# The rounding of the last feed-forward moved from VectorE to TensorE's accumulator, with GpSimd preparing its magnitudes

## The chip, the core and the metric

One Trainium2 chip, one of its cores. The metric is the device time of one execution in microseconds (us). The core's engines run side by side, each through its own list of instructions in order: TensorE (PE; PEld is its weight load), VectorE (DVE), ScalarE (ACT), GpSimd (POOL) and SyncE (SP), which here starts most of the transfers. Engines wait for one another by semaphores. SBUF is the on-chip memory, PSUM the memory that TensorE writes its sums into.

## What is computed

Four blocks of attention and feed-forward over a residual `x` of 64 x 64 rows of 128 numbers. The change is in the last feed-forward, which quantises its inputs and its hidden rows to four bits:

```
def fake_quant_nvfp4(x, global_scale):
    xb = x.reshape(sh[:-1] + (sh[-1] // BLOCK, BLOCK))          # BLOCK = 16
    amax = jnp.max(jnp.abs(xb), axis=-1, keepdims=True)
    sc = jnp.clip(amax / FP4_MAX * global_scale, 0.0, FP8_MAX)
    sc8 = sc.astype(jnp.float8_e4m3fn).astype(jnp.float32)
    dq = sc8 / global_scale
    safe_dq = jnp.where(dq == 0.0, 1.0, dq)
    a = jnp.clip(jnp.abs(xb) / safe_dq, 0.0, FP4_MAX)
    q = jnp.sign(xb) * _FP4_VALS[jnp.digitize(a, _FP4_MIDS)]    # 0, 0.5, 1, 1.5, 2, 3, 4, 6
    return (q * dq).reshape(sh)
...
gate_out = nvfp4_linear(x, gate_w, s_in[0])
up_out = nvfp4_linear(x, up_w, s_in[0])
hidden = jax.nn.silu(gate_out) * up_out
return nvfp4_linear(hidden, down_w, s_in_down[0])
```

A number is rounded to the four-bit grid by adding a large magnitude and taking it away again: with M = max(|r| * 2^22, 1.5 * 2^22), the f32 sum r + M keeps only the bits that the grid has, and (r + M) - M is the rounded quotient. A clamp to -6 ... 6 ends it.

## The kernel before

The rows are cut into 32 tiles of 128 rows (`T`), taken in 16 pairs (`IT`). All work is written out by hand, engine by engine; the order on each engine is the order in the text. The last feed-forward, `ffn3`, runs in steps `d` = 1 to 19 that `fp4_order` calls on every engine alike. In a step, pair `d` gets its gate and up products, pair `d - 1` is multiplied and measured, pair `d - 2` is rounded, pair `d - 3` is scaled, turned and multiplied by the down weights, and pair `d - 4` is added to `x` and stored.

For the hidden rows of one pair (128 x 1024, f32, two halves of 512, `HALVES`):
- VectorE, `measure_group`: gate times up (L1821), the largest magnitude of each block of 16 (L1824), then six operations on 128 x 64 (L1825 to L1830) that turn it into a scale and its reciprocal `inv`. Three of the small tiles (`top`, `magic`, `least`) lie in PSUM (`fp4_ps`), the others in SBUF (`fp4_s`, in the trace a part of `big`).
- GpSimd, `fp4_quotients`: rows times reciprocal, two halves, into `fp4_r` (L1278 through the helper `over_blocks`).
- ScalarE, `magnitudes`: |r| * 2^22 into `fp4_m` (L1015).
- VectorE, `round_group`: r + max(m, 1.5 * 2^22), two halves (L1849), max(m, 1.5 * 2^22) minus that (L1852), the clamp (L1853).
- GpSimd, `fp4_scaled`: the clamped numbers times the scale into `q_out` (L1278, 128 x 1024).
- TensorE: turns them (L897), ScalarE empties PSUM (L1199), TensorE multiplies by the down weights (L921), VectorE adds to `x` (L1859).

The last pair (`FP4_LAST`) has a version of its own, with the quotients on VectorE and the magnitudes in PSUM. For the first nine steps GpSimd also has the "side" work, the quantisation of the rows that enter this feed-forward, four tiles at a time: `side_scales`, `side_divided`, `side_lifted` (L1341, L1342), `side_rounded` (L1345, L1346), `side_scaled`; ScalarE and VectorE have small parts in it. It began in the attention stage before. TensorE turns its result (L638, `turn_quantised`) ahead of each pair's gate and up products (L908).

Of the kernel before, what the change touches and what calls it, by code (L numbers as in the profile page):

```python
# [55 lines left out]
def flamingo(nc, x_d, ctx_d, mask_d, gx_d, gf_d, attn_d, f0_d, moe_d, f2_d, f3_d, const_d, out_d):  # L56
# [108 lines left out]

    with ExitStack() as stack:
# [330 lines left out]
        def _(pe):  # L497
# [401 lines left out]

            def ffn3(d, px, h, ph, done):  # L900
                if px is not None:
                    pe.wait_ge(side_steps, SIDE_STEPS * (px * NS // SIDE + 1))
                    turn_quantised(1, px * XW, side_q)
                    for s in range(NS):
                        pe.wait_ge(xnT_ready[NS - 1], IT * FFN3 + px + 1)
                        pe.wait_ge(hid_ready[NS - 1], IT + px)
                        for n in range(2):
                            last = nc.tensor.matmul(lifts[:, s, :] if n else bank(s, 1), xqT[s], wT[:, 2 + n, :], start=True, stop=True,  # L908
                                                    skip_group_check=True)
                        last.then_inc(h_psum[s], 1)  # L910
# [1271 lines left out]
```

## Time and profile before

| | us |
|---|---|
| median of 3 runs | 1073.33 (1072.93 to 1074.2) |
| the profiled execution | 1076.13 |
| its span in the trace | 1074.3 |
| busy in the span: PE / DVE / ACT / POOL | 902.3 / 876.0 / 679.1 / 579.2 |

The page gives the busy time of each engine over the whole span, and then in 40 slices of 26.9 us. Those slices differ: through the attention stages TensorE is at 90% and more, and its granted clock (PEclk, 1.0 is 2.4 GHz and 0.5 is 1.2 GHz) is full; in the last five slices, which are the last feed-forward, it is busy 30 to 50% at half clock, and VectorE at 90% and more. So the stage has to be read by itself: a table of stretches, the timelines of single engines, and the groups of instructions by line. Lines that begin a timeline row are the start and the duration in us.

### The profile page before, as it was taken

How to read it: one execution, taken by the hardware profiler on the slowest of the kernel's cores; microseconds unless marked ns; L12 is line 12 of the kernel's file. 1: busy time of each engine (PE TensorE's matmuls, PEld its weight loads, DVE VectorE, ACT ScalarE, POOL GpSimd, SP SyncE). 2: the span in 40 equal slices, each digit the busy share in tenths (PEclk: the TensorE clock that was granted, in tenths of full speed). 3: DMA queues.
4: the chain of work that ended last, by engine and by line, in shares of the span. 5: the costliest groups of instructions: out<-in, count | busy, mean ns of one | idle time of the engine just before them, and what ended most of it. 6: DMA issues, size and time to landing. Idle time of an engine off the chain costs nothing.

```text
span 1074.3 us, 30007 instructions
## 1 busy us (share of the span) xinstructions
PE 902.3 (84%) x11481; PEld 695.2 (65%) x11481; DVE 876.0 (82%) x2284; ACT 679.1 (63%) x1740; POOL 579.2 (54%) x691
## 2 busy tenths in 40 slices
PE   8999999999999942899879999978989999634453
PEld 5888889978887731466547787854457777412232
DVE  6989988878899971557558989869978999799997
ACT  6888864377786620254537777768867888644553
POOL 6444402253367676213187777425563688667744
PEclk9999999999999966799979999989999999755555
DMA  8770000000000011456211111000000000000000
GB/s 215 154 277 3 2 2 2 2 2 3 2 23 27 27 43 54 141 150 186 74 37 31 29 29 30 12 1 2 2 2 2 3 2 2 2 5 16 15 20 26
DMA packets 60527, 44.43 MB, mean 41 GB/s; under 512 B 15196, under 2 KB 55781, under 8 KB 59366
## 3 DMA queue, kind: packets, MB, share of 16 engines
q1 hardware_dynamic: 55718, 34.09, 10.9%
q0 software_dynamic: 4096, 8.34, 2.7%
q8 instruction: 90, 1.47, 0.6%
q14 instruction: 47, 0.39, 0.1%
q10 hardware_dynamic: 576, 0.13, 0.1%
HBM read 23.73 MB, written 18.87 MB: 40 GB/s over the span
## 4 chain that ended last, share of the span: by engine, by line
PE 60%; DVE 22%; issue 6%; POOL 5%; ACT 3%; DVEq 2%; DMA 1%; POOLq 0%; SPq 0%; another core or an unknown queue 0%; ACTq 0%
PE ps L777 10%; PE ps L735 9%; PE ps L708 7%; PE ps L618 4%; PE ps L749 4%; DVE rowmax L1977 3%; PE ps L528 3%; PE ps L812 3%; PE ps L821 3%; PE ps L813 3%; PE ps L672 2%; DVE sm L1983 2%; PE ps L688 2%; PE ps L628 2%; DVE big L1849 2%
## 5 line engine op out<-in xcount | busy, mean ns | idle before, releaser
L1977 DVE TENSOR_REDUCE rowmax<-ps 128x16 f32<-128x1024 f32 x128 | 155.5, 1215 | 27.9 <-PE ps L708 26.6
L1084 ACT ACTIVATE pr<-ps 128x512 f32<-128x512 f32 x256 | 139.0, 595 | 56.9 <-PE ps L777 54.1
L1983 DVE TENSOR_TENSOR sm<-ps,rowmax 128x512 f32<-128x512 f32 x256 | 164.8, 685 | 3.4
L777 PE MATMUL ps<-cst,sm 128*128 128x128 f32 x1024 | 142.5, 279 | 15.9 <-DVE sm L1983 12.8
L735 PE MATMUL ps<-vbd,pr 128*64 128x18 f32 x4096 | 141.6, 212 | 0.4 <-ACT pr L1084 0.3
L735 PEld LDWEIGHTS ps<-vbd,pr 128*64 128x64 f32 x4096 | 133.9, 138 | 5.0 <-ACT pr L1084 1.2
L777 PEld LDWEIGHTS ps<-cst,sm 128*128 128x128 f32 x1024 | 111.8, 141 | 36.0 <-issue 25.6
L1407 POOL TENSOR_SCALAR xn<-x_sb,mv_all,rstd_all 128x128 f32<-128x128 f32 x122 | 98.6, 808 | 35.6 <-PE ps L672 28.2
L963 ACT ACTIVATE qbd<-ps,bqp,cst 128x128 f32<-128x128 f32 x256 | 104.9, 465 | 6.4 <-issue 2.0
L1248 POOL DMA_INDIRECT big<-expert_out,row_g x64 | 68.2, 1066 | 49.4 <-DMA expert_out<-xn_all 23.0
L1264 POOL DMA_INDIRECT slots<-xn_all,row_s x64 | 64.9, 1015 | 35.2 <-DVE sm L1983 15.8
L1240 POOL TENSOR_TENSOR rstd_all<-mv_all,cst 128x1 f32<-128x1 f32 x64 | 36.2, 567 | 78.0 <-DVE mv_all L1955 37.6
L908 PE MATMUL ps<-wT,xqT_both 128*128 128x512 bf16 x60 | 28.3, 627 | 56.0 <-ACT xqT_both L1049 53.9
L1021 ACT ACTIVATE vbd<-ps 64x128 f32<-64x128 f32 x192 | 53.3, 278 | 23.1 <-PE ps L528 14.8
L1254 POOL TENSOR_TENSOR rstd_all<-mv_all,cst 128x1 f32<-128x1 f32 x60 | 34.6, 577 | 61.6 <-DVE mv_all L1949 54.1
L1278 POOL TENSOR_TENSOR q_out<-q_r,q_s 128x1280 bf16<-128x1280 f32 (+2 forms) x18 | 37.9, 2107 | 50.0 <-DVE q_r L1782 43.7
L1098 ACT ACTIVATE oT<-ps 128x128 f32<-128x128 f32 x128 | 35.5, 277 | 46.1 <-PE ps L681 43.7
L749 PE MATMUL ps<-wo,oT 128*128 128x128 f32 x256 | 61.5, 322 | 2.2 <-ACT oT L1098 1.6
L1636 DVE SCALAR_TENSOR_TENSOR x_sb<-ps,tg,x_sb 128x128 f32<-128x128 f32 x192 | 54.7, 290 | 10.5 <-PE ps L886 7.6
L528 PE MATMUL ps<-wv,ctxT 128*64 128x64 f32 x1024 | 53.7, 235 | 3.9 <-ACT big L976 3.8
L1474 POOL TENSOR_TENSOR hid<-sm 128x512 f32<-128x512 f32 x16 | 23.0, 1439 | 62.4 <-DMA sm<-slots 62.4
L1916 DVE RECIPROCAL rden<-ps 128x16 f32<-128x16 f32 x128 | 32.5, 254 | 25.3 <-PE ps L751 10.7
(311 smaller groups left out, 2346.2 us busy)
## 6 DMA issues: line engine op xcount, KB each, us to landing
slots<-hT SPq DMA_DIRECT2D x8, 1024.0 KB, 12.0
sm<-slots SPq DMA_DIRECT2D x32, 256.0 KB, 3.3
expert_out<-xn_all SPq DMA_DIRECT2D x16, 256.0 KB, 3.0
ew<-in_L_ffn_w SPq DMA_DIRECT2D x24, 128.0 KB, 2.6
out<-x_sb SPq DMA_DIRECT2D x32, 64.0 KB, 1.5
slots<-xn_all,row_s POOLq DMA_INDIRECT x64
big<-expert_out,row_g POOLq DMA_INDIRECT x64
x_sb<-in_x SPq DMA_DIRECT2D x1, 512.0 KB, 4.6
```

The lines of the kernel that those rows point to most:

```text
L528: last = nc.tensor.matmul(dst[a * S:(a + 1) * S, b * S:(b + 1) * S].rearrange("p (r w) -> p r w", r=RG), ctxT[:, t * P + b * S:t * P + (b ...
L708: last = nc.tensor.matmul(bank(0, r)[:, b * P:(b + 1) * P], qbd[x][rows, b * S:(b + 1) * S, :].rearrange("d q h -> d (q h)"), keys[rows, : ...
L735: last = nc.tensor.matmul(dst[:, :, h2, :], probs[:, h2, :], heads[:, :, h2, :], start=True, stop=True, skip_group_check=True)
L749: last = nc.tensor.matmul(mixed[:, M_Y], oT[x][:, :], wo[l][:, :], start=True, stop=(l != 2))
L777: last = nc.tensor.transpose(turned[b][:, r * P:(r + 1) * P], sm[x][:, c:c + P], ident)
L963: last = nc.scalar.activation(qbd[y][:, :, a], src[:, P:2 * P], ACT.Identity, scale=parity[:, a:a + 1], bias=bqp[l][:, a:a + 1])
L1084: nc.scalar.activation(pr[y][:, b, :], turned[b], ACT.Exp, scale=SCALE).then_inc(p_ready[y], 1)
L1248: nc.gpsimd.indirect_dma_start(got[i % 2][s][:, k, :], None, eo_d, bass.IndirectOffsetOnAxis(ap=row_g[:, k, t:t + 1].bitcast(U32), axis=0) ...
L1264: nc.gpsimd.indirect_dma_start(slots_d[c], bass.IndirectOffsetOnAxis(ap=row_s[:, c, u:u + 1].bitcast(U32), axis=0), xn_all[:, u * D:(u + 1 ...
L1407: nc.gpsimd.tensor_scalar(xn[buf][:, :], xt, mv_all[:, 2 * u:2 * u + 1], rstd_all[:, u:u + 1], ALU.subtract, ALU.mult).then_inc(xn_ready[b ...
L1977: v.tensor_reduce(row3, sc, AX.X, ALU.max).then_inc(rowmax_ready[x], 1)
L1983: v.tensor_tensor(sm[x][:, :].rearrange("p (r g k) -> p r g k", r=RG, k=S)[:, part], sc[:, part], row3[:, part].unsqueeze(3).broadcast_to( ...
```

## The change

- ScalarE writes |r| without the factor, as 16-bit numbers (`fp4_m` becomes bf16, with two buffers).
- GpSimd gets a new step, `fp4_raised`: max(m * 2^22, 1.5 * 2^22), in place, two halves, behind `fp4_scaled` of the pair before.
- TensorE adds up the rounded quotient in PSUM (`sums`, two banks): r through the f32 identity (`take_quotients`), plus M through `ident_b`, minus M through the new `minus_b` (`round_quotients`).
- VectorE's `round_group` keeps only the clamp, out of PSUM, two halves. The last pair stays as it was.
- The sums take PSUM banks: `top`, `magic` and `least` move to SBUF, and the two gate products of a pair share one bank, so the second waits for ScalarE to have read the first (`gate_ready`). TensorE turns the side's rows at the end of a step for the next one.

```
+        fp4_m = late[:, 3 * HW:4 * HW].bitcast(BF16).rearrange("p (k n) -> p k n", k=2)
...
-        fp4_ps = bank(1, 2)[:, 0:3 * (HW // Q16)].rearrange("p (n b) -> p n b", n=3)
+        sums = [bank(1, 2), bank(1, 1)]
...
+        def gate_bank(px, s):
+            return bank(s, 1) if px == 0 else bank(0, 1)
...
+            def take_quotients(g):
+                for n, part in enumerate(HALVES):
+                    pe.wait_ge(quotients[1], 2 * g + n + 1)
+                    if g > 0:
+                        pe.wait_ge(rounded, 2 * (g - 1) + n + 1)
+                    nc.tensor.matmul(sums[n], ident, fp4_r[0][:, part], start=True, stop=False, skip_group_check=True).then_inc(summed, 1)
+
+            def round_quotients(g):
+                for n, part in enumerate(HALVES):
+                    pe.wait_ge(raised, 2 * g + n + 1)
+                    nc.tensor.matmul(sums[n], ident_b[:, :], fp4_m[:, g % 2, part], start=False, stop=False, skip_group_check=True)
+                    nc.tensor.matmul(sums[n], minus_b[:, :], fp4_m[:, g % 2, part], start=False, stop=True, skip_group_check=True).then_inc(summed, 1)
...
+                if g is not None:
+                    take_quotients(g)
                 if px is not None:
...
                     for s in range(NS):
...
+                        if s == 1:
+                            pe.wait_ge(gate_ready[0], IT + px + 1)
+                        nc.tensor.matmul(gate_bank(px, s), xqT[s], wT[:, 2, :], start=True, stop=True, skip_group_check=True).then_inc(h_psum[s], 1)
...
-                    m = lifts[:, n, :] if last else fp4_m[:, part]
-                    nc.scalar.activation(m, fp4_r[last][:, part], ACT.Abs, scale=2.0 ** 22).then_inc(lifted, 1)
+                    m = lifts[:, n, :] if last else fp4_m[:, g % 2, part]
+                    nc.scalar.activation(m, fp4_r[last][:, part], ACT.Abs, scale=2.0 ** 22 if last else 1.0).then_inc(lifted, 1)
...
             def fp4_quotients(g):
                 pool.wait_ge(quant_step[1], inverses_found(g))
                 if g > 0:
-                    pool.wait_ge(rounded, g)
+                    pool.wait_ge(lifted, 2 * g)
+                    pool.wait_ge(summed, SUM_STEPS * (g - 1) + NS)
...
+            def fp4_raised(g):
+                for n, part in enumerate(HALVES):
+                    m = fp4_m[:, g % 2, part]
+                    pool.wait_ge(lifted, 2 * g + n + 1)
+                    nc.gpsimd.tensor_scalar(m, m, 2.0 ** 22, 1.5 * 2.0 ** 22, ALU.mult, ALU.max).then_inc(raised, 1)
...
+            v.tensor_scalar(minus_b[:, :], ident, -1.0, None, ALU.mult)
...
-                top, magic, least = (fp4_ps[:, n, :] for n in range(3))
+                top, magic, least = (fp4_s[:, n, :] for n in range(7, 10))
...
             def round_group(g):
-                last = int(g == FP4_LAST)
-                r, m, b = fp4_r[last], fp4_m, fp4_b[last]
...
+                b = fp4_b[int(g == FP4_LAST)]
+                if g < FP4_LAST:
+                    if g > 0:
+                        dve.wait_ge(q_ready[1], g)
                     for n, part in enumerate(HALVES):
...
+                        dve.wait_ge(summed, SUM_STEPS * g + NS + n + 1)
+                        v.tensor_scalar(b[:, part], sums[n], 6.0, -6.0, ALU.min, ALU.max).then_inc(rounded, 1)
                     return
...
-                    link(v.scalar_tensor_tensor(r[:, part], m[:, part], 1.5 * 2.0 ** 22, r[:, part], ALU.max, ALU.add), n == 1)
-                if g > 0:
-                    dve.wait_ge(q_ready[1], g)
-                link(v.scalar_tensor_tensor(b, m, 1.5 * 2.0 ** 22, r, ALU.max, ALU.subtract))
-                v.tensor_scalar(b, b, 6.0, -6.0, ALU.min, ALU.max).then_inc(rounded, 1)
```

In what follows each row is a line of the kernel's text, the operation, out<-in with the elements of the output, and in brackets the semaphores it waits for. GpSimd in a step without side work, before (L1278 is `over_blocks`: two halves of quotients, then the scaling of the pair before):

```order
L1278 TENSOR_TENSOR big<-big 128x512 [waits rounded,quant_step1]
L1278 TENSOR_TENSOR big<-big 128x512
L1278 TENSOR_TENSOR q_out<-big 128x1024 [waits rounded,hqT_psum1]
L1278 TENSOR_TENSOR big<-big 128x512 [waits rounded,quant_step1]
L1278 TENSOR_TENSOR big<-big 128x512
```

The same place in the changed kernel (L1317 is `over_blocks`, L1360 the raise):

```order
L1317 TENSOR_TENSOR big<-big 128x512 [waits summed,lifted,quant_step1]
L1317 TENSOR_TENSOR big<-big 128x512
L1317 TENSOR_TENSOR q_out<-big 128x1024 [waits rounded,hqT_psum1]
L1360 TENSOR_SCALAR big<-big 128x512 [waits lifted] x2
L1317 TENSOR_TENSOR big<-big 128x512 [waits summed,lifted,quant_step1]
```

The two raises stand behind the scaling, and the quotients wait for `summed` and `lifted` where they waited for `rounded`.

VectorE in such a step, before (measurement, residual, rounding of the pair before):

```order
L1821 SCALAR_TENSOR_TENSOR big<-ps,unscale,gate_both 128x1024 [waits gate_ready1,gate_ready0]
L1824 TENSOR_REDUCE ps<-big 128x64 [waits hid_ready1]
L1825 TENSOR_SCALAR big<-ps 128x64 [waits quant_step1]
L1826 TENSOR_SCALAR ps<-big 128x64 [waits quant_step1]
L1827 TENSOR_TENSOR big<-ps,big 128x64 [waits quant_step1]
L1828 TENSOR_TENSOR big<-ps,big 128x64 [waits quant_step1]
L1829 TENSOR_SCALAR ps<-big 128x64 [waits quant_step1]
L1830 RECIPROCAL big<-ps 128x64 [waits quant_step1]
L1859 SCALAR_TENSOR_TENSOR x_sb<-ps,unscale,x_sb 128x256 [waits y_ready1,y_ready0]
L1849 SCALAR_TENSOR_TENSOR big<-big 128x512 [waits lifted] x2
L1852 SCALAR_TENSOR_TENSOR big<-big 128x1024 [waits q_ready1,quant_step1]
L1853 TENSOR_SCALAR big<-big 128x1024 [waits quant_step1]
```

The same place in the changed kernel:

```order
L1870 SCALAR_TENSOR_TENSOR big<-ps,unscale,gate_both 128x1024 [waits gate_ready1,gate_ready0]
L1873 TENSOR_REDUCE big<-big 128x64 [waits hid_ready1]
L1874 TENSOR_SCALAR big<-big 128x64 [waits quant_step1]
L1875 TENSOR_SCALAR big<-big 128x64 [waits quant_step1]
L1876 TENSOR_TENSOR big<-big 128x64 [waits quant_step1]
L1878 TENSOR_TENSOR big<-big 128x64 [waits quant_step1]
L1879 TENSOR_SCALAR big<-big 128x64 [waits quant_step1]
L1880 RECIPROCAL big<-big 128x64 [waits quant_step1]
L1906 SCALAR_TENSOR_TENSOR x_sb<-ps,unscale,x_sb 128x256 [waits y_ready1,y_ready0]
L1893 TENSOR_SCALAR big<-ps 128x512 [waits summed,q_ready1]
L1893 TENSOR_SCALAR big<-ps 128x512 [waits summed]
```

The rounding's four operations have become two clamps that read PSUM (`ps`), and the small operations have lost their PSUM operands.

TensorE in such a step, before (turns of the side's rows, gate and up products, turns of the hidden rows, down products):

```order
L638 MATMUL ps<-ident_b,big 128x128 [waits side_steps]
L638 MATMUL ps<-ident_b,big 128x128
L908 MATMUL ps<-wT,xqT_both 128x512 [waits hid_ready1,xnT_ready1]
L908 MATMUL ps<-wT,xqT_both 128x512
L908 MATMUL ps<-wT,xqT_both 128x512 [waits hid_ready1,xnT_ready1]
L908 MATMUL ps<-wT,xqT_both 128x512
L897 MATMUL ps<-ident_b,q_out 128x128 [waits q_ready1]
L897 MATMUL ps<-ident_b,q_out 128x128 x7
L921 MATMUL ps<-wT,hqT 128x128 [waits x_done1,hqT_ready0]
```

The same place in the changed kernel (L916 adds the quotients, L936 a gate, L939 the two ups, L921 and L922 the two 16-bit magnitudes):

```order
L916 MATMUL ps<-big,cst 128x512 [waits rounded,quotients1] x2
L936 MATMUL ps<-wT,xqT_both 128x512 [waits hid_ready1,xnT_ready1]
L939 MATMUL ps<-wT,xqT_both 128x512 x2
L936 MATMUL ps<-wT,xqT_both 128x512 [waits gate_ready0]
L904 MATMUL ps<-ident_b,q_out 128x128 [waits q_ready1]
L904 MATMUL ps<-ident_b,q_out 128x128 x7
L921 MATMUL ps<-big,ident_b 128x512 [waits raised]
L922 MATMUL ps<-big,minus_b 128x512
L921 MATMUL ps<-big,ident_b 128x512 [waits raised]
L922 MATMUL ps<-big,minus_b 128x512
L953 MATMUL ps<-wT,hqT 128x128 [waits x_done1,hqT_ready0]
```

Six matmuls of 512 columns are new, and the second gate waits for ScalarE.

## Rows read from the trace of the kernel before

**Rows 1.** Stretches: length; busy (x count) PE, PEld, DVE, ACT, POOL; clock; DMA, GB/s.

```profile
950.00:975.00 25.00, 12.15 (x66) 6.77 (x66) 23.99 (x39) 11.95 (x22) 20.22 (x18) 0.50 0.04 11
975.00:1000.00 25.00, 11.47 (x62) 6.37 (x63) 23.83 (x38) 12.49 (x22) 18.32 (x14) 0.50 0.05 16
1000.00:1025.00 25.00, 12.83 (x72) 7.23 (x70) 24.04 (x42) 11.98 (x21) 14.32 (x12) 0.50 0.05 16
```

**Rows 2.** VectorE's timeline, one step: start, duration, line, operation.

```profile
1031.43 1.28 DVE L1821 SCALAR_TENSOR_TENSOR big<-ps,unscale,gate_both 128x1024 f32<-128x1024 f32 x1
1032.74 1.23 DVE L1824 TENSOR_REDUCE ps<-big 128x64 f32<-128x1024 f32 x1
1034.00 0.22 DVE L1825 TENSOR_SCALAR big<-ps 128x64 f32<-128x64 f32 x1
...
1035.30 0.56 DVE L1830 RECIPROCAL big<-ps 128x64 f32<-128x64 f32 x1
1035.78 0.38 DVE L1859 SCALAR_TENSOR_TENSOR x_sb<-ps,unscale,x_sb 128x256 f32<-128x256 f32 x1
1036.08 1.28 DVE L1849 SCALAR_TENSOR_TENSOR big<-big 128x512 f32<-128x512 f32 x2
1037.39 1.22 DVE L1852 SCALAR_TENSOR_TENSOR big<-big 128x1024 bf16<-128x1024 f32 x1
1038.65 0.43 DVE L1853 TENSOR_SCALAR big<-big 128x1024 bf16<-128x1024 bf16 x1
1038.99 1.28 DVE L1821 SCALAR_TENSOR_TENSOR big<-ps,unscale,gate_both 128x1024 f32<-128x1024 f32 x1
```

**Rows 3.** GpSimd's timeline, the same step; in brackets the idle time before.

```profile
1031.66 2.08 POOL L1278 TENSOR_TENSOR big<-big 128x512 f32<-128x512 f32 x2 [3.60 <-DVE big L1853]
1033.69 1.93 POOL L1278 TENSOR_TENSOR q_out<-big 128x1024 bf16<-128x1024 bf16 x1
```

**Rows 4.** Costliest groups, attention: count, busy us, mean ns, idle before.

```profile
L1983 DVE TENSOR_TENSOR sm<-ps,rowmax 128x512 f32<-128x512 f32 x256 | 164.8, 685 | 3.4
```

**Rows 5.** GpSimd's timeline, operations with scalars.

```profile
854.50 0.61 POOL L1346 TENSOR_SCALAR hT<-hT 128x512 bf16<-128x512 bf16 x1
856.29 0.80 POOL L1407 TENSOR_SCALAR xn<-x_sb,mv_all,rstd_all 128x128 f32<-128x128 f32 x1
859.05 0.33 POOL L1329 TENSOR_SCALAR hT<-hT 128x32 f32<-128x32 f32 x1
...
864.96 1.50 POOL L1341 TENSOR_SCALAR hT<-hT 128x512 f32<-128x512 f32 x1 [0.79 <-ACT hT L1005]
```

**Rows 6.** One line's min/median/max ns, and both engines' timelines where they meet.

```profile
L1963 DVE TENSOR_SCALAR mv_all<-mv_all x8: 170/171/793, 821.1 to 931.0; 128x4 f32<-128x4 f32 x8
...
930.55 1.26 POOL L1342 TENSOR_TENSOR hT<-hT 128x512 f32<-128x512 f32 x1
931.04 0.79 DVE L1963 TENSOR_SCALAR mv_all<-mv_all 128x4 f32<-128x4 f32 x1
...
963.84 1.47 POOL L1346 TENSOR_SCALAR hT<-hT 128x512 bf16<-128x512 bf16 x1
964.87 0.72 DVE L1853 TENSOR_SCALAR big<-big 128x1024 bf16<-128x1024 bf16 x1
```

**Rows 7.** TensorE's timeline: f32 at full clock, bf16 at half.

```profile
488.22 1.02 PE L813 MATMUL ps<-q_r,ew 128*128 128x512 f32 x2
...
1034.72 1.89 PE L908 MATMUL ps<-wT,xqT_both 128*128 128x512 bf16 x4 [3.14 <-ACT xqT_both L1049]
```

**Rows 8.** Table of stretches, columns as in rows 1.

```profile
1032.00:1036.00 4.00, 1.28 (x4) 0.46 (x5) 3.76 (x9) 1.74 (x4) 3.62 (x3) 0.74 0.01 2
```

**Rows 9.** VectorE's timeline, starts of three steps.

```profile
938.67 1.28 DVE L1821 SCALAR_TENSOR_TENSOR big<-ps,unscale,gate_both 128x1024 f32<-128x1024 f32 x1
...
946.95 1.28 DVE L1821 SCALAR_TENSOR_TENSOR big<-ps,unscale,gate_both 128x1024 f32<-128x1024 f32 x1
...
982.17 1.28 DVE L1821 SCALAR_TENSOR_TENSOR big<-ps,unscale,gate_both 128x1024 f32<-128x1024 f32 x1
```

More of the change, by code:

```diff
@@ L40 @@
 MASK_PARTS = 8
-FP4_WEIGHT_STEPS, MEASURE_STEPS, ROUND_STEPS = 16, 7, 3
+FP4_WEIGHT_STEPS, MEASURE_STEPS, SUM_STEPS = 16, 7, 4
 HW = NS * F2
@@ L161, in inverses_found @@
     def inverses_found(g):
-        return FP4_WEIGHT_STEPS + MEASURE_STEPS * (g + 1) + ROUND_STEPS * max(g - 1, 0)
+        return FP4_WEIGHT_STEPS + MEASURE_STEPS * (g + 1)
     with ExitStack() as stack:
@@ L190, in flamingo @@
         ident_b = sb("ident_b", [P, P], BF16)
+        minus_b = sb("minus_b", [P, P], BF16)
         dup_b = sb("dup_b", [P, P], BF16)
@@ L356, in flamingo @@
         x_biased = sems("x_biased")
-        kq_psum, k_ready, qbd_ready = (sems(n) for n in ("kq_psum", "k_ready", "qbd_ready"))
+        kq_psum, k_ready = sems("kq_psum"), sems("k_ready")
+        raised, summed = sem("raised"), sem("summed")
         v_psum, v_taken = sems("v_psum"), sems("v_taken")
@@ L901, in ffn3 @@
                 if px is not None:
-                    pe.wait_ge(side_steps, SIDE_STEPS * (px * NS // SIDE + 1))
-                    turn_quantised(1, px * XW, side_q)
+                    pe.wait_ge(xnT_ready[NS - 1], IT * FFN3 + px + 1)
+                    pe.wait_ge(hid_ready[NS - 1], IT + px)
                     for s in range(NS):
[L905 to L910, printed above, removed]
+                        if s == 1:
+                            pe.wait_ge(gate_ready[0], IT + px + 1)
+                        nc.tensor.matmul(gate_bank(px, s), xqT[s], wT[:, 2, :], start=True, stop=True, skip_group_check=True).then_inc(h_psum[s], 1)
+                        if s == 0:
+                            for x in range(NS):
+                                nc.tensor.matmul(lifts[:, x, :], xqT[x], wT[:, 3, :], start=True, stop=True, skip_group_check=True)
@@ L916, in ffn3 @@
                         turn_hidden(s, turned_hidden(ph, s))
+                if g is not None:
+                    round_quotients(g)
+                if ph is not None:
                     for s in range(NS):
@@ L923, in ffn3 @@
                         last.then_inc(y_ready[s], 1)
+                if d >= 1 and d + 1 < IT:
+                    turn_side(d + 1)
             pair_order(pe, ffn2)
@@ L1059, in gates3 @@
                     act.wait_ge(h_psum[s], IT + px + 1)
-                    nc.scalar.activation(gate[s][:, :], bank(s, 1), ACT.Silu, scale=unscale[:, 0:1]).then_inc(gate_ready[s], 1)
+                    nc.scalar.activation(gate[s][:, :], gate_bank(px, s), ACT.Silu, scale=unscale[:, 0:1]).then_inc(gate_ready[s], 1)
             def attention(l):
@@ L1201, in ffn3 @@
             def ffn3(d, px, h, ph, done):
+                if d == 1:
+                    empty_quantised(FFN3, 1)
                 if 0 <= d - 2 <= FP4_LAST:
@@ L1204, in ffn3 @@
                 if px is not None:
-                    empty_quantised(FFN3, px)
                     gates3(px)
@@ L1210, in ffn3 @@
                     empty_hidden(IT + ph, [turned_hidden(ph, s) for s in range(NS)])
+                if d >= 1 and d + 1 < IT:
+                    empty_quantised(FFN3, d + 1)
                 if side_at(T + 2 + d, 7) is not None:
@@ L1368, in ffn3 @@
                     fp4_scaled(d - 3)
+                if 0 <= d - 2 < FP4_LAST:
+                    fp4_raised(d - 2)
                 side_pool(T + 2 + d)
@@ L1827, in measure_group @@
                 link(v.tensor_tensor(total, magic, share, ALU.add))
-                link(v.tensor_tensor(sc8, magic, total, ALU.subtract))
-                link(v.tensor_scalar(least, sc8, -(1.0 - 2.0 ** -22), 2.0 ** -9, ALU.mult, ALU.max))
+                minuend, subtrahend, sign = (magic, total, -1.0) if g == FP4_LAST else (total, magic, 1.0)
+                link(v.tensor_tensor(sc8, minuend, subtrahend, ALU.subtract))
+                link(v.tensor_scalar(least, sc8, sign * (1.0 - 2.0 ** -22), 2.0 ** -9, ALU.mult, ALU.max))
                 link(v.reciprocal(inv, least), g == FP4_LAST)
```

24 lines of the change are left out of this document (15 added, 9 removed).

## The prediction

> **What bounds the kernel now.** I read the table of stretches first, then each engine's timeline over one step of the last feed-forward, then who waits for whom. From 950 to 1050 us VectorE is busy nearly all the time (24.04 of 25 us), GpSimd 14 to 20, TensorE about half, and TensorE at the lower of its two clocks, 1.2 GHz [rows 1]. One step (one pair of tiles) lasts 7.56 us, from one L1821 to the next, and VectorE has no gap in it [rows 2]. By starts its parts are: L1821 1.31, the reduction L1824 1.26, the five small operations L1825 to L1829 1.30, the reciprocal 0.48, the residual L1859 0.30, and the rounding: L1849 twice 1.31, L1852 1.26, L1853 0.34. That is 7.56. GpSimd works 4.0 us of the step and then waits 3.6 for VectorE's clamp [rows 3]. So whatever leaves VectorE here shortens the step, until GpSimd's loop or TensorE is late.
>
> **VectorE.** Removed per step: 1.31 + 1.26 + 0.34 = 2.91 us. Added: two clamps of 128x512 out of PSUM. The nearest row, L1983 of the attention, takes 0.685 and reads PSUM too [rows 4]; two of them cost 1.33 by starts. Bounds 1.1 (the clamp reads one tensor where L1983 reads two) to 1.42. VectorE alone would then need 7.56 - 2.91 + 1.33 = 5.98 us.
>
> **GpSimd, the new work.** Two raises per step (mult, max on 128x512 bf16, in place). No row shows this pair of operations at this size, so the price is the open number. Nearest in shape, type and number of constants is L1346, also two operations on 128x512 bf16 in place: 0.61 us [rows 5]. Below that I see no reason to go under 0.55. From above: L1341, one operation on 128x512 f32, takes 1.50; L1329 has the very pair mult, max, but on 32 f32 elements, 0.33, and L1407, two operations on 128 elements, 0.80; the line through those two, (0.80 - 0.33)/96 = 4.9 ns an element, gives 2.7 us for 512 [rows 5]. I take 0.61, because it is the one row with the same tile and type, and keep 2.7 as the other end. The Trainium skill (GPSIMD Engine Reference, section 3.1) has a loop body of up to two operations limited by the port at 1.03 cycles an element; at the page's 1.2 GHz that is an estimate of 0.44 us for 512 elements plus the call, and L1346 agrees with it while L1341 does not.
>
> GpSimd's own sum becomes 4.0 + 2 x 0.6 = 5.1 us by starts: quotients 2.03, scaling 1.88, raises 1.2 [rows 3, 5].
>
> **The new contention.** The small operations of the measurement move from PSUM to SBUF, since PSUM's bank is needed for the sums. Before, each had one operand in PSUM and took 0.22 beside a working GpSimd [rows 2, 3]. Rows show what an operation wholly in SBUF meets: L1963 takes 0.17 in the median, but 0.79 when it started inside GpSimd's L1342; it ended at 931.83, GpSimd's at 931.81. Likewise L1853 stretched from 0.43 to 0.72 behind L1346 [rows 2, 6]. The Trainium skill (SBUF — State Buffer, section "Who interferes with whom") says that a VectorE operation with two SBUF inputs, or in a two-port mode, and a GpSimd operation exclude each other, and the second to start waits for the first to end; the trace agrees (0.79 against 0.17). By the rows alone, then, a small operation can each time wait for a whole GpSimd instruction. How many do? GpSimd's next quotients need this measurement's reciprocal, so during the five small ones it has only what is left of scaling and raises. VectorE reaches the first small operation 2.57 us after its last clamp; GpSimd by then has done the scaling (1.9, started up to 0.7 late behind the quotients) and is in the raises. So I count two blocked, three free.
>
> **The new step.** The chain is a loop: reciprocal, quotients, scaling of the group before, two raises, then the rest of the next group's small operations, reciprocal. From the reciprocal's start to GpSimd's start 0.70 (0.56 plus 0.14), GpSimd 5.1, the second small operation 0.1 behind the last raise, three small ones 0.7: **6.6 us** against 7.56, about 0.95 less. VectorE's own 5.98 leave 0.6 for the two blocked operations. Each 0.1 us more in a raise costs 0.2 a step; the break-even is 0.61 + 0.95/2 = 1.1 us per raise.
>
> **TensorE, added.** Two f32 matmuls of 512 columns (L813: two in 1.02 at 2.4 GHz with the second's tail, so up to 2.0 at 1.2 GHz) and four bf16 ones (L908: four in 1.89 at 1.2 GHz) [rows 7]. With about 3.9 us a step now (12.83 in 25 us [rows 1]) this makes 7.6 to 7.8 at 1.2 GHz: TensorE would then bind there, no gain. At 2.4 GHz it is about 4 us and hidden. In 1032 to 1036 the granted clock was 0.74 in a stage that otherwise stands at 0.50 [rows 8], with TensorE half idle; nearly unbroken work should bring more of that, so I take the higher clock for most of the stage. The gates' second matmul now waits for ScalarE's first gate (one bank for both); the gate is wanted a step later, so it is hidden by VectorE's 5 us of other work. ScalarE's magnitudes keep their size; the side group's turns only move a step ahead. The extra table minus_b at the start is one 128x128 operation, 0.2 us at most.
>
> **The sum.** Six undisturbed steps from 1008.73 on (the later starts are 7.56 apart as in rows 2): 6 x 0.95 = 5.7. The first step with a rounding, 938.67 to 946.95, lasts 8.28 us [rows 9] and should come to the plain 6.6: 1.7. The four-step groups with the side work are two, 35.2 us each (946.95 to 982.17 [rows 9]): GpSimd is busy 38.5 of 50 us there [rows 1], 27 per group, 16 of it its own four steps; with 4 x 5.1 and the same 11 it has 31.5, and I allow 2.5 for its waits on ScalarE's part of the side work, an estimate. That is 34, so 2.4 for both. Together 9.8; I give back 0.8 for stretches at the lower clock. Change -9 us. The profiled execution took 1076.13 (span 1074.3), 2.8 above the median of 1073.33; I set the difference against the median: **1064.3 us**.
>
> **Rivals.**
> - *Raises at the f32 price* (slower). Point: above 1.1 us per raise. At 1.50 a step is 6.6 + 2 x 0.89 = 8.4, with the side groups about +16: 1089. At 2.7 it is 10.8 and about +50: 1123. For it: L1341, L1329 and L1407. Against: L1346.
> - *TensorE stays at 1.2 GHz* and binds at 7.6 a step, as long as before: 1073, within 0.2%. For it: 0.50 in nearly the whole stage [rows 1]. Against: 7.6 us of work in 7.6 leaves no gaps, and gaps are what the stage has now.
> - *The raise has a price between*, 0.8 to 1.1: -5 to 0, 1068 to 1073.
> - *It doesn't do what it says*: more than two small operations blocked, as the scaling slips under them. One more costs at most one GpSimd instruction, but the loop holds the quotients back, so 0.3 a step, 4 us: 1068.
>
> **How the numbers follow.** Forecast with its near variants (1060 to 1069) 0.60, lower clock 0.08, price between 0.10, f32 price 0.22 (a third of it at 1.50). For 8 in 10 the range takes in the first three and the 1.50 end: 1059 to 1090. The likeliest case alone: 1060 to 1069. A measurement of this kernel tells 0.2%, 2.1 us, from no change. Faster 0.67, the same 0.08, slower 0.25.
>
> **What would show it.** The raise's mean near 0.61; L1821's successor every 6.6 us after 1009 us; two of five small operations at 0.4 to 0.6 and three near 0.2; granted clock well above 0.50 there; GpSimd without its 3.6 us wait. The forecast is wrong if the raise takes over 1.1 us, if the clock stays at 0.50, or if more than two small operations stretch.

## The result, and the profile after

| | before | after |
|---|---|---|
| median, us | 1073.68 (10 runs) | 1087.03 (9 runs, 1085.34 to 1089.85) |
| ratio, 95% interval | | 1.0117 [1.0102, 1.0133] |
| profiled execution, us | 1076.13 | 1085.94 |
| its span, us | 1074.3 | 1084.1 |

The changed kernel is 1.2% slower, some 12.6 us by the ratio (13.4 by the medians), where 9 us less was forecast. The table of stretches shows which engine sets the pace now; in the kernel before it was VectorE [rows 1]. The columns are those of [rows 1]:

```profile
950.00:975.00 25.00, 14.52 (x72) 6.48 (x72) 19.17 (x26) 9.34 (x18) 22.28 (x17) 0.80 0.04 11
...
1000.00:1025.00 25.00, 18.15 (x79) 7.16 (x79) 18.91 (x27) 11.22 (x20) 24.75 (x18) 0.84 0.05 14
```

VectorE fell from 24 to 19 of 25 us, as the change meant; GpSimd rose from 14.32 to 24.75 of 25 in the last stretch, and the granted clock from 0.50 to 0.80 and more. GpSimd's timeline over one step, and VectorE's, to be set beside [rows 2, 3]; the last line is TensorE's:

```profile
1032.56 2.08 POOL L1317 TENSOR_TENSOR big<-big 128x512 f32<-128x512 f32 x2
1034.59 1.94 POOL L1317 TENSOR_TENSOR q_out<-big 128x1024 bf16<-128x1024 bf16 x1
1036.49 3.81 POOL L1360 TENSOR_SCALAR big<-big 128x512 bf16<-128x512 bf16 x2
1040.27 2.08 POOL L1317 TENSOR_TENSOR big<-big 128x512 f32<-128x512 f32 x2
...
1034.34 1.27 DVE L1870 SCALAR_TENSOR_TENSOR big<-ps,unscale,gate_both 128x1024 f32<-128x1024 f32 x1
...
1036.90 0.26 DVE L1874 TENSOR_SCALAR big<-big 128x64 f32<-128x64 f32 x1
1037.19 0.19 DVE L1875 TENSOR_SCALAR big<-big 128x64 f32<-128x64 f32 x1
1037.42 0.23 DVE L1876 TENSOR_TENSOR big<-big 128x64 f32<-128x64 f32 x1
1037.68 0.23 DVE L1878 TENSOR_TENSOR big<-big 128x64 f32<-128x64 f32 x1
1037.94 0.53 DVE L1879 TENSOR_SCALAR big<-big 128x64 f32<-128x64 f32 x1
...
1041.00 0.69 DVE L1893 TENSOR_SCALAR big<-ps 128x512 bf16<-128x512 f32 x1 [1.00 <-PE ps L922]
1041.61 1.28 DVE L1870 SCALAR_TENSOR_TENSOR big<-ps,unscale,gate_both 128x1024 f32<-128x1024 f32 x1
...
1040.36 0.39 PE L921 MATMUL ps<-big,ident_b 128*128 128x512 bf16 x1 [1.16 <-POOL big L1360]
```

GpSimd has no gap: quotients 2.03 by starts, scaling 1.90, the two raises 3.78, together 7.71. VectorE waits 1.00 for TensorE's sum before its clamp, and TensorE waited 1.16 for the raise. The raise (L1360) and the side group's clamp beside it, by line (duration min/median/max in ns):

```profile
L1360 POOL TENSOR_SCALAR big<-big x30: 1915/1920/1932, 938.2 to 1069.2; 128x512 bf16<-128x512 bf16 x30
...
L1392 POOL TENSOR_SCALAR hT<-hT x8: 614/614/615, 852.1 to 1007.6; 128x512 bf16<-128x512 bf16 x8
```

One raise takes 1.92 us, three times L1392 (L1346 in the kernel before [rows 5]), which has the same tile, the same type and also two constants, and it does so all 30 times.

Where the 9.8 us of the span lie is read from VectorE's starts of gate times up (L1821 before, L1870 after). The last column is the run with the raise at the price that the forecast took, which comes below:

| us | before | after | cheap raise |
|---|---|---|---|
| start to the first of these | 934.07 | 931.49 | 931.83 |
| two steps, to the first side group | 12.88 | 13.27 | 12.72 |
| the two side groups, four steps each | 69.34 | 81.44 | 68.81 |
| five plain steps | 37.84 | 38.51 | 31.83 |
| last pair, to the end | 20.17 | 19.39 | 19.11 |

The plain steps cost nearly what they cost before, 7.70 a step against 7.57: GpSimd's sum happens to be VectorE's old one. The loss is in the side groups, 12.1 us, where GpSimd has its other work to do as well. The first of these groups and the plain steps in the table of stretches of the kernel after:

```profile
944.76:985.78 41.02, 24.82 (x120) 10.63 (x118) 32.97 (x48) 17.21 (x32) 37.72 (x31) 0.83 0.03 10
...
1026.20:1064.71 38.51, 28.48 (x149) 13.18 (x149) 31.47 (x56) 19.10 (x36) 38.51 (x26) 0.91 0.06 18
```

GpSimd works 37.72 us of the group's 41.02, and all 38.51 of the plain steps. The 2 to 3 us ahead of the stage are not the change's: a kernel whose code is the old one up to there (the run with the small tiles alone, below) reached this point at 931.46, others of this study at 931.5 to 934.9.

### The profile page after: what moved, and what is told of

It reads as the page before. It is cut to its first block, busy times and chain, and to the rows that moved or that the text cites. A ratio compares the mean times of both kernels' runs of the same rounds, so it can differ in the third digit from the quotient of the medians.

```text
span 1084.1 us, 30295 instructions
## 1 busy us (share of the span) xinstructions
PE 934.9 (86%) x11601; PEld 702.4 (65%) x11601; DVE 865.6 (80%) x2255; ACT 677.8 (63%) x1740; POOL 630.5 (58%) x721
## 4 chain that ended last, share of the span: by engine, by line
PE 60%; DVE 17%; POOL 11%; issue 6%; ACT 3%; DVEq 2%; DMA 1%; POOLq 0%; SPq 0%; another core or an unknown queue 0%; ACTq 0%
PE ps L784 10%; PE ps L742 9%; PE ps L715 7%; POOL big L1360 5%; PE ps L625 4%; PE ps L756 4%; PE ps L535 3%; DVE rowmax L2024 3%; PE ps L819 3%; PE ps L828 3%; PE ps L820 3%; POOL q_out L1317 3%; POOL big L1317 2%; PE ps L679 2%; PE ps L695 2%
## 5 line engine op out<-in xcount | busy, mean ns | idle before, releaser
L1317 POOL TENSOR_TENSOR q_out<-q_r,q_s 128x1280 bf16<-128x1280 f32 (+2 forms) x18 | 37.9, 2107 | 49.9 <-DVE q_r L1831 43.6
L916 PE MATMUL ps<-big,cst 128*128 128x512 f32 x60 | 42.0, 830 | 21.4 <-POOL big L1317 21.1
L1360 POOL TENSOR_SCALAR big<-big 128x512 bf16<-128x512 bf16 x30 | 57.1, 1921 | 0.2
```

Of the source, the lines that this page charges most:

```text
L1317: return nc.gpsimd.tensor_tensor(dst.rearrange("p (n w) -> p n w", w=width), src.rearrange("p (n w) -> p n w", w=width), factor.unsqueeze( ...
L1360: nc.gpsimd.tensor_scalar(m, m, 2.0 ** 22, 1.5 * 2.0 ** 22, ALU.mult, ALU.max).then_inc(raised, 1)
```

## The experiments

The theory after this trace: one term, the raise's price, put GpSimd in VectorE's place. Its rival was that the new chain of hand-offs over four engines, and the small operations that wait for GpSimd, would have cost the gain at any price of the raise.

**Max, min in place of mult, max.** ScalarE gives the factor back, so the raise is a pair of bounds like L1392.

```
-                    nc.scalar.activation(m, fp4_r[last][:, part], ACT.Abs, scale=2.0 ** 22 if last else 1.0).then_inc(lifted, 1)
+                    nc.scalar.activation(m, fp4_r[last][:, part], ACT.Abs, scale=2.0 ** 22).then_inc(lifted, 1)
...
-                    nc.gpsimd.tensor_scalar(m, m, 2.0 ** 22, 1.5 * 2.0 ** 22, ALU.mult, ALU.max).then_inc(raised, 1)
+                    nc.gpsimd.tensor_scalar(m, m, 1.5 * 2.0 ** 22, 2.0 ** 100, ALU.max, ALU.min).then_inc(raised, 1)
```

> The changed kernel with one edit: ScalarE writes the magnitudes already multiplied by 2^22, so that GpSimd's raise needs no product and is the pair max, min (the min is against 2^100 and changes nothing) instead of mult, max; size, type and place stay. Theory 1 (the price of the pair of operations is the whole fault): the raise falls from 1.92 to about 0.61, as the min, max pair of the same tile and type costs in the profile, GpSimd's sum a step from 7.7 to 5.1, the step to 6.6 or a little less, and the whole to 1064 (1060 to 1069), some 23 us under the changed kernel. Rival 2 (the hand-offs are the fault: each half now goes ScalarE, GpSimd, TensorE, VectorE, and VectorE's small operations wait for GpSimd): the raise gets cheap, GpSimd gets gaps, VectorE still waits for TensorE's sums, the step stays at 7.4 or more, and the whole at 1073 or more. Rival 3 (this pair with such large constants costs 1.92 too): nothing changes, 1087.

Measured: 1092.8 us, ratio 1.0161 [1.0144, 1.0178], worse than the change itself. The raise in this run by line, and GpSimd's timeline over a step:

```profile
L1360 POOL TENSOR_SCALAR big<-big x30: 1913/1914/2267, 938.2 to 1074.0; 128x512 bf16<-128x512 bf16 x30
...
1029.70 1.93 POOL L1317 TENSOR_TENSOR q_out<-big 128x1024 bf16<-128x1024 bf16 x1
1031.71 3.97 POOL L1360 TENSOR_SCALAR big<-big 128x512 bf16<-128x512 bf16 x2
1035.76 2.07 POOL L1317 TENSOR_TENSOR big<-big 128x512 f32<-128x512 f32 x2
```

Theory 1 missed and rival 3 held: max, min costs 1.91 too. So the product alone is not what makes it dear, and "two bounds on bf16" doesn't make it cheap.

**No raise.** TensorE waits for ScalarE's magnitudes (`lifted`) and GpSimd's step is left out; ScalarE multiplies by 2^22.

```
-                    pe.wait_ge(raised, 2 * g + n + 1)
+                    pe.wait_ge(lifted, 2 * g + n + 1)
...
-                    pool.wait_ge(lifted, 2 * g + n + 1)
-                    nc.gpsimd.tensor_scalar(m, m, 2.0 ** 22, 1.5 * 2.0 ** 22, ALU.mult, ALU.max).then_inc(raised, 1)
+                    pass
```

> The changed kernel with the two raises of a step left out: TensorE adds and takes away the magnitudes (times 2^22, written by ScalarE) as they are. What is left out is the lower bound of the magnitudes, so quotients under 1.5 are not rounded on the grid of half steps. It gives the end where a raise costs nothing and GpSimd's sum is 3.9 a step. Theory 1: VectorE's own sum is then what is left, 6.0 a step plus a blocked small operation, so 6.0 to 6.4 and 1058 to 1062; between this and the changed kernel the time is proportional to the price of the raise once GpSimd binds. Rival 2 (hand-offs): 7.4 a step or more and 1073 or more, as in the run with the cheap raise, since the chain over four engines is still there less one link. TensorE as the new bound would show as both runs equal, with VectorE waiting for the sums and TensorE busy nearly all the time.

Measured: 1059.14 us, ratio 0.9843 [0.9827, 0.9859]. One step on VectorE, and what GpSimd waits for:

```profile
1017.22 1.28 DVE L1869 SCALAR_TENSOR_TENSOR big<-ps,unscale,gate_both 128x1024 f32<-128x1024 f32 x1
...
1019.78 0.20 DVE L1873 TENSOR_SCALAR big<-big 128x64 f32<-128x64 f32 x1
...
1021.76 1.28 DVE L1892 TENSOR_SCALAR big<-ps 128x512 bf16<-128x512 f32 x2
1022.95 1.28 DVE L1869 SCALAR_TENSOR_TENSOR big<-ps,unscale,gate_both 128x1024 f32<-128x1024 f32 x1
...
1021.62 2.08 POOL L1317 TENSOR_TENSOR big<-big 128x512 f32<-128x512 f32 x2 [1.77 <-DVE big L1879]
```

In the plain steps VectorE binds again, at 5.73 each, without a wait for TensorE, and all five small operations take 0.20 to 0.22. The hand-offs cost nothing there, and the runs with a cheap raise below, which have all of them, keep 6.4 a step; for the plain steps that rival has fallen. The rest of the change is worth 16 us (1075.24 in this comparison before), and the raise alone turns that into a loss.

**Max alone, for the price.** The same edit on ScalarE, the raise as one operation, and the side group's one-operation max made a pair.

```
...
-    nc.gpsimd.tensor_scalar(m, m, 2.0 ** 22, 1.5 * 2.0 ** 22, ALU.mult, ALU.max).then_inc(raised, 1)
+    nc.gpsimd.tensor_scalar(m, m, 1.5 * 2.0 ** 22, None, ALU.max).then_inc(raised, 1)
...
-    side_step(m, 7, nc.gpsimd.tensor_scalar(side_m, side_m, 1.5 * 2.0 ** 22, None, ALU.max))
+    side_step(m, 7, nc.gpsimd.tensor_scalar(side_m, side_m, 1.5 * 2.0 ** 22, 2.0 ** 100, ALU.max, ALU.min))
```

> Only prices are wanted. The changed kernel with the raise as one operation, max, on the same 128x512 bf16 tile (ScalarE multiplies by 2^22), and with the side group's one-operation max on f32 (1.50 us) made a pair, max with min against 2^100. If the number of operations sets the price, the raise takes about half of 1.92, near 1.0, and the side's max, min on f32 more than 1.50, towards 2.6. If a pair of min and max goes a fast way that others don't, the raise takes 0.9 or more, not less than the pair's 0.61, and the side's pair on f32 falls to 0.6 to 1.0. If the type sets it, the raise takes 0.6 and the side's pair stays at 1.5 or more.

Measured, one run: 1076.92 us. Both lines:

```profile
L1360 POOL TENSOR_SCALAR big<-big x30: 1479/1483/1520, 940.5 to 1059.7; 128x512 bf16<-128x512 bf16 x30
...
L1387 POOL TENSOR_SCALAR hT<-hT x8: 1918/1924/1926, 848.6 to 993.1; 128x512 f32<-128x512 f32 x8
```

One operation 1.48, two 1.92, on bf16 and f32 alike (the side's max alone on f32: 1.50, L1341 in [rows 5]). None of the three cases foreseen fits as a whole. The type, on which the forecast leaned, doesn't matter. What is left is what sets L1392 apart: its order (min first, then max), its constants or its place.

**The small tiles alone.** The kernel before, with `top`, `magic` and `least` in SBUF, as the change puts them.

```
...
-                top, magic, least = (fp4_ps[:, n, :] for n in range(3))
+                top, magic, least = (fp4_s[:, n, :] for n in range(7, 10))
```

> The kernel before with one part of the change alone: the three small tiles of the measurement that lay in PSUM lie in SBUF. There the five small operations start under GpSimd's scaling, which runs 0.3 us before them to 1.6 us after their start. Theory 1 (a VectorE operation wholly in SBUF waits for the end of the GpSimd instruction it meets): the first of them takes 1.4 to 1.6 instead of 0.22, the other four stay near 0.22, the step goes from 7.56 to about 8.9 because VectorE binds there, and with 14 to 15 steps the whole is 15 to 20 us longer, 1088 to 1094. Rival (the two share, and the long small operations of the changed kernel come from GpSimd's crowded time alone): each small operation grows by 0.1 at most, 1074 to 1080.

Measured: 1095.04 us, ratio 1.0182 [1.0165, 1.0199]; 19.8 us over the kernel before (1075.24 in this comparison) and 1 us above what was expected. VectorE's step, and the GpSimd instruction that it meets:

```profile
1016.16 1.28 DVE L1821 SCALAR_TENSOR_TENSOR big<-ps,unscale,gate_both 128x1024 f32<-128x1024 f32 x1
...
1018.73 1.70 DVE L1825 TENSOR_SCALAR big<-big 128x64 f32<-128x64 f32 x1
...
1025.13 1.28 DVE L1821 SCALAR_TENSOR_TENSOR big<-ps,unscale,gate_both 128x1024 f32<-128x1024 f32 x1
...
1018.46 1.92 POOL L1278 TENSOR_TENSOR q_out<-big 128x1024 bf16<-128x1024 bf16 x1
```

L1825 takes 1.70 in place of 0.22 and ends at 1020.43, GpSimd's scaling at 1020.38; the step is 8.97. So where VectorE binds, this part of the change costs 1.4 us a step. The Trainium skill (SBUF — State Buffer, "Who interferes with whom") has the shared pair of ports held for a whole instruction by whoever came first, where VectorE works in a two-port mode; this trace agrees (1.70, to the end of the scaling).

**Min, max.** The two bounds of the first experiment turned round in the raise, and, the other way, in the side group's clamp, with the side's max on f32 as min, max too.

```
...
-    nc.gpsimd.tensor_scalar(m, m, 2.0 ** 22, 1.5 * 2.0 ** 22, ALU.mult, ALU.max).then_inc(raised, 1)
+    nc.gpsimd.tensor_scalar(m, m, 2.0 ** 100, 1.5 * 2.0 ** 22, ALU.min, ALU.max).then_inc(raised, 1)
...
-    side_step(m, 7, nc.gpsimd.tensor_scalar(side_m, side_m, 1.5 * 2.0 ** 22, None, ALU.max))
+    side_step(m, 7, nc.gpsimd.tensor_scalar(side_m, side_m, 2.0 ** 100, 1.5 * 2.0 ** 22, ALU.min, ALU.max))
...
-    side_step(m, 10, nc.gpsimd.tensor_scalar(side_b, side_b, 6.0, -6.0, ALU.min, ALU.max))
+    side_step(m, 10, nc.gpsimd.tensor_scalar(side_b, side_b, -6.0, 6.0, ALU.max, ALU.min))
```

> As the run with max, min (ScalarE multiplies by 2^22), but the two operations of the raise in the other order: min against 2^100, then max. So far max, min on this tile took 1.91, max alone 1.48, mult, max 1.92, while min, max with 6 and -6 took 0.61 on a tile of the side group. The side group's clamp is turned round as well, to max against -6, then min against 6, and its one-operation max on f32 (1.50) becomes min, max. Theory 1 (the order min, then max has a fast way of its own): the raise 0.61, the side's clamp 1.9, GpSimd's sum 5.1 a step, the step 5.8 to 6.6 and the whole 1060 to 1066. Theory 2 (the constants or the values decide: small ones are fast): the raise stays at 1.92, the clamp at 0.61, the whole at 1087 to 1093. Theory 3 (the place of the tile decides): raise 1.92 and clamp 0.61 too; 2 and 3 are not told apart here. The side's f32 operation as min, max: 0.6 to 1.1 if the order decides for f32 as well, 1.92 if bf16 is needed too.

Measured: 1067.76 us, ratio 0.9940 [0.9927, 0.9953]. The three lines:

```profile
L1360 POOL TENSOR_SCALAR big<-big x30: 613/614/702, 940.8 to 1051.3; 128x512 bf16<-128x512 bf16 x30
...
L1387 POOL TENSOR_SCALAR hT<-hT x8: 614/614/615, 848.1 to 989.9; 128x512 f32<-128x512 f32 x8
...
L1392 POOL TENSOR_SCALAR hT<-hT x8: 1924/1925/1926, 852.7 to 998.8; 128x512 bf16<-128x512 bf16 x8
```

All three lines change as the order does: 0.61 for min, max, whatever the type, the tile and the constants, and 1.92 for the clamp that was turned round. So theory 1 is shown for the prices; the time lies 1.8 us above the 1060 to 1066 that went with it.

**The raise on VectorE**, between the reduction and the small operations, as max alone with the factor left to ScalarE; GpSimd's step goes.

```
+            def raise_group(g):
+                for n, part in enumerate(HALVES):
+                    m = fp4_m[:, g % 2, part]
+                    dve.wait_ge(lifted, 2 * g + n + 1)
+                    v.tensor_scalar(m, m, 1.5 * 2.0 ** 22, None, ALU.max).then_inc(raised, 1)
...
```

> The changed kernel with the raises on VectorE instead of GpSimd: max alone (ScalarE multiplies by 2^22), two of 128x512 bf16 a step, put between the reduction and the small operations. Without any raise VectorE's step was 5.73. In the kernel before, L1853 of two operations on 128x1024 bf16 took 0.43, 0.34 by starts, so a half is about 0.22. Theory 1 (VectorE binds, each engine's own sum decides): 5.73 + 0.45 = 6.2 a step, some 0.45 x 14 = 6 us over the run without raises, 1064 to 1067, GpSimd waiting again. Rival (VectorE's SBUF operations collide with GpSimd's scaling, as L1825 did at 1.70 when it lay in SBUF): the first raise waits for the scaling's end, but that end is then only 0.1 to 0.4 off, so up to 0.4 a step more, 1068 to 1072.

Measured: 1062.01 us, ratio 0.9883 [0.9869, 0.9897]. VectorE's timeline, one step (L1859 is the raise):

```profile
1017.45 1.27 DVE L1868 SCALAR_TENSOR_TENSOR big<-ps,unscale,gate_both 128x1024 f32<-128x1024 f32 x1
...
1020.01 0.49 DVE L1859 TENSOR_SCALAR big<-big 128x512 bf16<-128x512 bf16 x2
1020.42 0.18 DVE L1874 TENSOR_SCALAR big<-big 128x64 f32<-128x64 f32 x1
...
1023.59 1.27 DVE L1868 SCALAR_TENSOR_TENSOR big<-ps,unscale,gate_both 128x1024 f32<-128x1024 f32 x1
```

Two raises take 0.41 by starts on VectorE, and push the small operations behind GpSimd's scaling, so none is stretched: 6.14 a step where 6.2 was expected, and 2 us under the expected 1064 to 1067. It saves 12.2 us against the kernel before (1074.23 in this comparison), more than the forecast promised.

**The change at the price that the forecast took.** Only the raise as min, max; the side group as in the change.

> The changed kernel with the raise as min, max and ScalarE's factor 2^22, the side group's operations as the change has them (clamp min, max at 0.61, one-operation max on f32 at 1.50). So it is the change under the very price that the prediction took. By the prediction's sum 1064.3 (1060 to 1069). By the run before, whose step was 6.42 with two small operations stretched: the same 6.42, and the side's pair of operations takes 2.11 instead of 2.53 us a group, so 0 to 3 us less than 1067.8: 1064 to 1068. If instead the price of the raise was not the only fault, 1070 or more.

Measured: 1064.57 us, ratio 0.9921 [0.9904, 0.9939]. A plain step on both engines:

```profile
1020.23 1.93 POOL L1317 TENSOR_TENSOR q_out<-big 128x1024 bf16<-128x1024 bf16 x1
1022.25 1.39 POOL L1360 TENSOR_SCALAR big<-big 128x512 bf16<-128x512 bf16 x2
1024.62 2.07 POOL L1317 TENSOR_TENSOR big<-big 128x512 f32<-128x512 f32 x2 [0.97 <-DVE big L1880]
...
1019.53 1.28 DVE L1870 SCALAR_TENSOR_TENSOR big<-ps,unscale,gate_both 128x1024 f32<-128x1024 f32 x1
...
1022.32 0.58 DVE L1875 TENSOR_SCALAR big<-big 128x64 f32<-128x64 f32 x1
...
1023.20 0.51 DVE L1878 TENSOR_TENSOR big<-big 128x64 f32<-128x64 f32 x1
...
1025.94 1.27 DVE L1870 SCALAR_TENSOR_TENSOR big<-ps,unscale,gate_both 128x1024 f32<-128x1024 f32 x1
```

The step is 6.41, GpSimd waits again, and two of the five small operations are stretched, each to the end of a raise. In a step of the side work it looks otherwise (GpSimd, VectorE, then TensorE):

```profile
987.36 1.49 POOL L1387 TENSOR_SCALAR hT<-hT 128x512 f32<-128x512 f32 x1 [4.12 <-ACT hT L1039]
...
989.01 1.24 DVE L1875 TENSOR_SCALAR big<-big 128x64 f32<-128x64 f32 x1
990.28 1.13 DVE L1876 TENSOR_TENSOR big<-big 128x64 f32<-128x64 f32 x1
991.45 0.98 DVE L1878 TENSOR_TENSOR big<-big 128x64 f32<-128x64 f32 x1
992.46 1.82 DVE L1879 TENSOR_SCALAR big<-big 128x64 f32<-128x64 f32 x1
...
997.75 1.29 DVE L1893 TENSOR_SCALAR big<-ps 128x512 bf16<-128x512 f32 x2 [2.58 <-PE ps L922]
...
991.38 3.78 PE L916 MATMUL ps<-big,cst 128*128 128x512 f32 x4 [5.10 <-POOL big L1317]
```

GpSimd waits 4.12 for ScalarE's part of the side work with the quotients queued behind it; then it works without a gap while VectorE measures, and four of five small operations each wait out a GpSimd instruction. That step lasts 12.74 us (986.21 to 998.95) where the kernel before took 10.97.

The stretches are not what ends it, for VectorE waits 2.58 for TensorE's sum afterwards. The take of the quotients (L916) stands first in TensorE's step, ahead of the gates, the turns and the sum: it waits 5.10 for GpSimd and then needs 3.78, where it takes 2.15 in a plain step of this run; the granted clock is 0.73 over this step and 1.00 from 1025 to 1050. Nor is it the raise's doing: in the run without any raise the same step lasts 13.12 (986.41 to 999.53), with the same four operations at 1.26, 1.13, 0.98 and 1.82 and the take at 3.78 after a wait of 5.12.

**Raise on VectorE, side group as min, max**, and **the kernel before with only that side edit**.

> The fastest so far (raises on VectorE, 1062.0) with the side group's max on f32 as min, max: 1.50 becomes 0.61 on GpSimd, eight times, four of these in the stage of the change. If GpSimd's end is late there, up to 4 x 0.89 = 3.6 us less, 1058.4; if GpSimd waits for ScalarE ahead of it anyway and VectorE binds, 1062. I expect 1060 to 1062, since GpSimd stood idle 4.2 and 5.5 us before that operation.

> The kernel before with only that edit in the side group (min, max in place of max alone, on f32). It tells how much of the run on VectorE belongs to it. GpSimd is not the bound there and waits 3.57 us before that operation, so 1072 to 1074, no change; if the side group's chain binds, up to 3 us less, 1071.

Measured: 1059.43 us, ratio 0.9874 [0.9852, 0.9896], and 1073.31 us, ratio 0.9996 [0.9985, 1.0006]. The side edit does nothing for the kernel before, and beside the raise on VectorE its worth can't be told from none (0.9883 and 0.9874, the intervals overlap). Either version with the raise on VectorE beats the kernel before, by 1.2 to 1.3%, and the changed one by more, and stands within 3 us of the run without any raise.

**Two more prices.** The raise as min alone (its lower bound is left out), the side's max as mult by 1, max.

> Prices only. The raise becomes one operation, min against 2^100, so the lower bound of the magnitudes is left out; the side group's max on f32 becomes the pair mult by 1, max. If min, max is one fast form of its own (the order decides), min alone takes the 1.48 of max alone and mult, max on f32 takes 1.92 like max, min. If a min in the first place is what makes it fast, min alone takes 0.61 or less. If a product costs more on f32, the line of the prediction (4.9 ns an element) gives 2.7 us for the side's pair, else 1.92.

Measured, one run: 1082.33 us; the prices:

```profile
L1360 POOL TENSOR_SCALAR big<-big x30: 1483/1485/1570, 940.5 to 1065.8; 128x512 bf16<-128x512 bf16 x30
...
L1387 POOL TENSOR_SCALAR hT<-hT x8: 1917/1933/1950, 848.5 to 995.9; 128x512 f32<-128x512 f32 x8
```

Min alone costs what max alone costs, 1.48; mult, max on f32 what max, min costs, 1.93. Of the pairs and single operations tried on 512 elements only min, then max takes 0.61, less than half of either operation alone.

## Why the prediction was wrong, point by point

- **The raise, 0.61 us: this step failed.** It measured 1.92. The forecast chose among the rows by size, type and number of constants ("the one row with the same tile and type"); the runs show that the operations and their order set the price: of min and max, min first takes 0.61 and max first 1.92, on the same tile and type. Mult, max takes 1.92 too; it was not tried turned round. The row with the very pair of operations was there, L1329, mult, max at 0.33 on 32 elements: from there to 1.92 on 512 is 3.3 ns an element, which one size alone could not have told. The forecast drew its line from there through L1407, subtract and multiply by columns at 4.9 ns an element, and so had 2.7 as the upper end. The estimate from the Trainium skill (GPSIMD Engine Reference, section 3.1), 0.44 us plus the call, fits min, max alone; for every other form tried in the raise the measurement decides.
- **The sum with that one term put right.** The run with the raise at 0.61 took 1064.57 us against a forecast of 1064.3. That is no proof of each term: against the profile of before, the five plain steps gave 6.0 us where six were to give 5.7, the first step with a rounding 0.13 (8.28 to 8.15) where 1.7 was expected, the side groups 0.5 where 2.4 was, the last pair 1.1, for which there was no term, and 2.2 of the span lay ahead of the stage, in scatter. The forecast also counted the step from 1008.73 twice, as the first of six and as the last of the second side group, 0.95 too much. Terms were missed on both sides and cancelled: that the total fits is luck.
- **The loop and its break-even.** Step 6.6 forecast, 6.41 measured at the price of 0.61; VectorE alone 5.98 forecast, 5.73 measured (the clamps 1.20 by starts, not 1.33, and the small operations in SBUF a little shorter than in PSUM). For a dear raise the formula was wrong: it had the rest of the measurement follow the last raise, so 9.2 a step at 1.92. Instead the measurement finished about when the first raise did, and the step is the larger of two sums, VectorE's and GpSimd's: 6.83 at 1.48 (2.04 + 1.89 + 2.90 by starts) and 7.70 at 1.92. The break-even of 1.1 us lies, by the line between 1064.57 at 0.61 and 1076.92 at 1.48 (14.2 us per us of raise), nearer 1.3 against 1074; the second is a single run, whose side max was made dearer as well, so this is rough. A small slip stands in GpSimd's own sum: 4.0 + 2 x 0.6 is 5.2; the 5.1 comes from the parts by starts.
- **Where the loss would be.** The rival "raises at the f32 price" was the right case, with a chance of 0.22, though not for its reason: bf16 and f32 cost the same. Its total for 1.50 (1089) came near the time of 1.92 by an overdrawn step; at 1.48 the run took 1076.92. That 1087.03 lies inside the stated 1059 to 1090 is owed to this overdrawn step, and is luck. The forecast's +16 for that case was for the whole kernel; measured were +13.4 in all, and 12.1 of the span lay in the side groups.
- **The contention** held as a mechanism: two of five small operations at 0.5 to 0.6 in the plain steps of the cheap raise, as counted. Missed was the side group, where four of five were stretched up to 1.82. The count had taken it that only scaling and raises can meet the small operations; there GpSimd's quotients were queued behind the side work and met them too. Nor had the forecast a term for TensorE's list, where the gates and the sum stand behind a take that waited 5.10 for these quotients. What each of the two costs in these groups was not told apart. At 0.61 they gave 0.5 us of 69.3, without any raise 5.8 (947.93 to 1011.47, 63.54).
- **TensorE.** The rise of the clock held: mean granted clocks of 0.80 to 0.91 where 0.50 stood. The f32 take was mis-sized by half, and the gates' wait was hidden as forecast. Both in the kernel after, the line L916 with its count, and the timeline:

```profile
L916 PE MATMUL ps<-big,cst x60: 592/697/1222, 937.2 to 1066.0; 128*128 128x512 f32 x60
...
1025.98 2.14 PE L916 MATMUL ps<-big,cst 128*128 128x512 f32 x4
...
1029.11 0.39 PE L936 MATMUL ps<-wT,xqT_both 128*128 128x512 bf16 x1 [0.35 <-ACT gate_both L1096]
```

L916 is issued 30 times and has 60 records: an f32 call of 512 columns shows as two. The forecast read L813's two records as two calls [rows 7]. Both takes of a step need 2.1 us, and TensorE in all 5.3 us with the cheap raise (20.64 of 25 us busy from 1025 to 1050, times 6.41), not 4. That still hides in the 6.4 of a plain step, though not by much; in the side step shown above it did not.

## What to carry to other kernels

Here a price on GpSimd belonged to an operation pair in its order. So look first for a row with that very pair in that order, and where there is only another size, take the price as unknown before trusting a row that shares no more than the tile. Before work goes to a half idle engine, add up that engine's list in the stretch where it has the most else to do: here the plain steps broke even and the groups with side work lost 12 us. And 0.4 us of VectorE for two raises, laid where GpSimd's scaling ends, cost less than 1.2 us on an engine with time to spare (1062.01 against 1064.57).

## What the runs showed that was not expected

- GpSimd's min, max with two constants is 0.61 us for 512 elements a partition; min or max alone 1.48 to 1.50, max, min and mult, max 1.91 to 1.93; what was tried on both bf16 and f32 cost the same on both.
- A dear raise doesn't shut VectorE out for its whole length. In the step of the kernel after that is shown above, L1875 to L1878 ran at 0.19 to 0.23 inside a raise that lasted from 1036.49 to 1038.40, and L1879, which met its end, was held to 1038.47. L1874 took 0.26 there, and 0.69 in the steps before and after, where it started with the raise (1028.77 and 1044.17). GpSimd's scaling, with two inputs, held L1825 to its very end. What the Trainium skill says of the whole instruction (SBUF — State Buffer, "Who interferes with whom") fits the scaling and not this, and here the measurement decides.
- Raises of equal length with a min in them cost 0.4 us more a step: 8.02 to 8.09 for max, min (1031.71 is 0.08 after the scaling's end) against 7.71 for mult, max (1036.49 is 0.04 before it), and 7.2 for min alone against 6.8 for max alone; at 0.61 the gap ahead of the raise is 0.09. Some 15 steps of 0.3 to 0.4 are 5 to 6 us, about what the first experiment was slower than the change. Why the gap is there stays open.
